# A two-layer graph-attention kernel: VectorE takes over a PSUM copy, ScalarE's normalisation moves up its queue, and each head's mask goes ahead of its sum

## The chip, the cores and the metric

One core of a Trainium2 chip (trn2) runs the kernel. The metric is the device time of one launch in microseconds (us), as the median of a few runs. Each core has TensorE (PE, with its weight loads shown apart as PEld), VectorE (DVE), ScalarE (ACT), GpSimd (POOL) and SyncE (SP). Every engine works its own instruction queue in order, and the queues meet only at semaphores, which this kernel places by hand.

## The reference, cut to what matters

```python
def layer1(x, adj, W, a):                       # x: (8, 1024, 128)
    h = x @ W
    s1, s2 = h @ a[:128, 0], h @ a[128:, 0]
    e = leaky_relu(s1[:, :, None] + s2[:, None, :], 0.2)
    att = softmax(where(adj > 0, e, -9e15))
    return elu(att @ h)
def layer2(x, adj, W, a_src, a_dst, beta_tilde, W_out):   # 8 heads of 16
    xp = einsum('bnd,hdf->bhnf', x, W)
    e = leaky_relu((xp . a_src)[..., :, None] + (xp . a_dst)[..., None, :], 0.2)
    e = e + softplus(beta_tilde) * log(adj + 1e-6)
    h = softmax(where(adj > 0, e, -inf)) @ xp
    return merge_heads(h) @ W_out.T
x = layernorm(x + layer1(x, adj, ...))
x = layernorm(x + layer2(x, adj, ...))
```

There are 8 batches of 1024 nodes with 128 features; the adjacency is 1024 x 1024 and shared. A row of it that is empty makes the softmax uniform, so the kernel adds the column sum of `h` (or `xp`) for such rows.

## The kernel before, in words

The nodes lie as 8 tiles of 128 partitions. The mask, transposed, stays on chip as `Gt` in 8 bits with the value EDGE = 0.125 for an edge, and `GtN` is its negative.

**Layer 1** is a software pipeline over the batches (`l0_steps`): step b on each engine does the products of batch b, the scores of batch b+1, the front (transposes, `x @ W`) of batch b+2, and for batches b-1 and b-2 what follows. Steps 2 to 5 are a hardware loop of two steps a turn. In such a step

- **ScalarE** does `score_terms` (three small `bd`, then `Rb`, L504), eight `Pt` (L512) with copies in between (`copy_h` after chunk 1, `elu` after 2, `copy_x1T` after 3, `copy_proj` after 5), then `copy_xT` (L486), `copy_es` (L534), `tables` (L572 to L575) and `normalise` (L543, eight instructions).
- **VectorE** does the column sum of `h` in three bf16 parts (`front_sums`, L720 to L726, on one partition), eight score chunks (L776) with `finish` (L817 to L785) before chunk 2 and `proj` (L831 to L842) before chunk 4, then `front_max` (L743, L745), `table_max` (L848), `front_terms` (L751 to L756), `tables` (L859 to L861) and `divide` (L796 to L810).
- **TensorE** does the attention products in eight tiles (L1080, and three small matmuls L1082 that add the three column-sum parts for empty rows). Between them stand: after tile 0 the transposes of `x1` (L1090), after tile 3 the layer-2 projection (L1096, L1098), after tile 4 the transposes of `x` (L1038), after tile 5 the front (L1047, L1049) and the transpose of the small tables (L1103), after tile 6 the spreads of two maxima (L1109, L1056), after tile 7 the spread of `s1` (L1065).
- **GpSimd** does `rsqrt_shift` (L406 to L409), the four tiny operations that give `normalise` its scale and shift.

The layer-2 projection lies in PSUM (`HH`). ScalarE's `copy_proj` (L525, three instructions) copies it to `xp`; it waits for `ed_ok`, the end of VectorE's `proj`, and TensorE's next front waits for `xp_ok`, the end of the copy.

**Layer 2** runs 64 heads, numbered n = 8b + h. A head needs, for each of 8 tiles, a comparison `C` (ScalarE does 5 to 7 of the 8 chunks, L561, VectorE the rest, L905), the mask `Hm` (VectorE, L915), the values `V` (GpSimd, three operations, L438, L444, L445), 136 matmuls (L1209 to L1213) and the sum of three parts (`parts`, VectorE, L942). VectorE's order in one turn is compare(n+1), parts(n-2), mask(n). TensorE's head n waits for mask(n), for V(n) and for parts(n-2), which frees its PSUM. GpSimd's values(n) waits for VectorE's compare(n-1). After head 1 of a batch comes `combine` (L953 to L956) of the batch before, after head 5 its statistics, after head 7 `normalise1` (L975).

Of the kernel before, what the change touches and what calls it, by code (L numbers as in the profile page):

```python
# [5 lines left out]
BF16 = mybir.dt.bfloat16  # L6
# [32 lines left out]
ACT_H, ACT_ELU, ACT_X1T, ACT_PROJ = 1, 2, 3, 5  # L39
# [27 lines left out]
def gnn_kernel(nc, x, adj, w0, a0, w1, a_src, a_dst, beta, w_out, out):  # L67
    ctx = ExitStack()
    with ctx:
# [12 lines left out]
        ones_col = sb("ones_col", [P, 1], BF16)  # L82
# [13 lines left out]
        csr = sb("csr", [1, D])  # L96
        crow0 = [sb(f"crow0{q}", [P, 3, D + 1], BF16) for q in range(2)]
# [76 lines left out]
        cs0_ps = HH[0:1, 2, 260:388]  # L174
# [191 lines left out]
        def _(pool):  # L366
# [6 lines left out]
            pool.memset(ones_col[:], 1.0)  # L373
# [6 lines left out]
            pool.wait_ge(set_lnk, 4)  # L380
            for q in range(2):
                pool.memset(crow0[q][0:1, 0, D:D + 1], float(N))
                pool.memset(hA[q][:, :, D:D + 1], 1.0)
# [3 lines left out]
            pool.memset(emptyb[:], 0.0).then_inc(pad_ok, 1)  # L387
# [25 lines left out]
            pool.wait_ge(set_lnk, 5)  # L413
# [11 lines left out]
            def values(b, h):  # L425


                n = b * H + h
                vl.begin(n)
                if h == 0:  # L430
                    pool.wait_ge(xp_ok, b + 1)
                    pool.wait_ge(bexp_ok, b + 1)
                if not (isinstance(b, int) and n < 4):
                    pool.wait_ge(hd_ps, n - 3)
                if not (isinstance(b, int) and n < 1):
                    pool.wait_ge(ccmp_v, n)
# [26 lines left out]
        def _(act):  # L463
# [114 lines left out]
            def step(b, q, _):  # L578
                if is_last(b):
                    elu(b - 1)  # L580
                    copy_x1T(b - 2)
                    copy_proj(b - 2)
                    copy_es(b - 2)
                    tables(b - 2)
                    normalise(b - 1, 1 - q)
                    compare(0, 0)
                    copy_x1T(b - 1)
                    compare(0, 1)
                    copy_proj(b - 1)
                    copy_es(b - 1)  # L590
                    return
# [5 lines left out]
                if not before(b, 2):  # L597
                    between[ACT_X1T] = lambda: copy_x1T(b - 2)
                    between[ACT_PROJ] = lambda: copy_proj(b - 2)
# [77 lines left out]
        def _(dve):  # L677
# [35 lines left out]
            def empty_rows():  # L713
                dve.wait_ge(deg_ps, 1)
                dve.wait_ge(pad_ok, 1)
                v.tensor_scalar(emptyb[0:1, :], OUT[0:1, 0:2, :].rearrange("p k n -> p (k n)"), 0.0, EDGE, ALU.is_equal, ALU.mult).then_inc(empty_ok, 1)
# [42 lines left out]
            def front_sums(b, q):  # L759
# [6 lines left out]
                cr = crow0[q][0:1, :, 0:D]  # L766
                three_parts(cl, cs0_ps, csr[:], cr[:, 0], cr[:, 1], cr[:, 2]).then_inc(hh_rd, 1)
# [55 lines left out]
            def proj(b):  # L823
# [10 lines left out]
                if is_first(b):  # L834
# [3 lines left out]
                            csr[:].rearrange("o (h f) -> o h f", h=H), *c3,  # L838
                            lambda: v.tensor_reduce(m8, edn, AX.X, ALU.max)).then_inc(ed_ok, 1)
# [24 lines left out]
            def step(b, q, half):  # L864
                if is_last(b):
                    finish(b - 1, 1 - q, half + q - 1)
                    proj(b - 2)
# [4 lines left out]
                    proj(b - 1)  # L872
# [10 lines left out]
                if not before(b, 2):  # L883
                    between[DVE_PROJ] = lambda: proj(b - 2)
# [94 lines left out]
            def l1_batch(b):  # L979


                for h in range(1, H + 1):
# [9 lines left out]
                    mask(bb, hh)  # L992
                    if is_first(b):
                        if h == T_FINISH:
                            finish(BS - 1, 1, BS // 2 - 1)
                        if h == T_PROJ + 1:
                            proj(BS - 1)
# [24 lines left out]
        def _(pe):  # L1022
# [18 lines left out]
            def front(b, q):  # L1041
# [5 lines left out]
                mm(cs0_ps, csx[q][:], W0[:, 0:D], start=True, stop=True)  # L1047
# [21 lines left out]
            def products(b, q, t0, t1):  # L1069
# [7 lines left out]
                for t in range(t0, t1):  # L1077
# [3 lines left out]
                    for k in range(3):  # L1081
                        last = mm(o, emptyb[:, t * P:(t + 1) * P], crow0[q][:, k, :], start=False, stop=k == 2)  # L1082
# [29 lines left out]
            def step(b, q, half):  # L1112

                if is_last(b):
# [9 lines left out]
                    pe.wait_ge(es_ok, b - 1)  # L1124
                    pe.wait_ge(edp_ok, b - 1)
# [57 lines left out]
            for k in range(2):  # L1183
                for c in range(NT):
                    last = mm(OUT[0:1, k, :], ones_col[:], Gt[:, c, k * 512:(k + 1) * 512],
# [105 lines left out]
```

## Time and profile before

| | us |
|---|---|
| median of 3 runs | 750.16 (749.52 to 750.65) |
| the profiled execution | 750.62 |
| its span | 748.8 |
| busy PE / DVE / ACT / POOL | 609.7 / 598.7 / 565.5 / 334.6 |

Times of the trace are counted from the start of the span. The profiled execution has 1.8 us outside its span and lies 0.46 us above the median. Busy times are averages over stages with different limits: layer 1 runs to about 286 us, layer 2 from there, and some 27 us are the end of the last batch.

### The profile page before, as it was taken

The numbers are of one execution on the slowest core, as the hardware profiler recorded it, in microseconds if no ns is written. First come the engines' busy times: TensorE is split into PE (matmuls) and PEld (weight loads), VectorE is DVE, ScalarE is ACT, GpSimd is POOL, SyncE is SP. The second block draws the span as 40 slices with busy tenths as digits, with TensorE's granted clock in tenths as the row PEclk, the third lists the DMA queues.
The fourth block names the chain that finished last, engine by engine and source line by source line (L and its number), as shares of the span: only waits on it lengthen the run. The fifth ranks groups of instructions, "written<-read, shape, count | busy, mean of one in ns | idle before, by whom it ended". The sixth has DMA issues, their size and how long they took to land.

```text
span 748.8 us, 25067 instructions
## 1 busy us (share of the span) xinstructions
PE 609.7 (81%) x10740; PEld 582.7 (78%) x10740; DVE 598.7 (80%) x991; ACT 565.5 (76%) x666; POOL 334.6 (45%) x264
## 2 busy tenths in 40 slices
PE   4659898878888767569899797897996996997983
PEld 3539797877878767569899797897996996997982
DVE  4755866748567728977999999999999999999873
ACT  2726964756748589659999999899799699799800
POOL 5000301202022420666677677576775676767800
PEclk9569999989999989898999899899899898999997
DMA  6600030311302322123325224224223224224020
GB/s 234 176 0 1 2 85 3 85 32 54 86 2 59 113 91 88 32 79 125 107 75 163 67 87 144 88 69 136 89 88 116 89 88 134 92 80 131 3 59 28
DMA packets 57064, 61.45 MB, mean 82 GB/s; under 512 B 5760, under 2 KB 47744, under 8 KB 56960
## 3 DMA queue, kind: packets, MB, share of 16 engines
q1 hardware_dynamic: 39200, 50.90, 21.2%
q10 hardware_dynamic: 17760, 8.95, 4.4%
q8 instruction: 92, 1.51, 0.8%
q14 instruction: 12, 0.10, 0.0%
HBM read 50.66 MB, written 8.65 MB: 79 GB/s over the span
## 4 chain that ended last, share of the span: by engine, by line
PE 40%; DVE 29%; ACT 15%; issue 9%; POOL 4%; DVEq 1%; DMA 1%; SPq 0%; POOLq 0%; ACTq 0%
PE HH L1211 8%; DVE Hm L915 7%; ACT Pt L512 7%; PE OUT L1211 7%; DVE C L905 7%; PE HH L1213 4%; PE OUT L1080 4%; PE OUT L1213 4%; PE HH L1049 3%; DVE Pt L776 3%; DVE Sb L942 2%; DVE yout L975 2%; POOL V L444 2%; ACT x1b L543 2%; DVE stats L781 1%
## 5 line engine op out<-in xcount | busy, mean ns | idle before, releaser
L561 ACT ACTIVATE C<-srow,cmpq 128x1024 uint8<-128x1024 f32 x363 | 379.0, 1137 | 1.7 <-PE OUT L1082 1.0
L444 POOL TENSOR_TENSOR V<-V 128x272 f32<-128x272 f32 x64 | 160.0, 2500 | 5.0
L1211 PE MATMUL HH<-V,Hm 128*128 128x102 bf16 x2048 | 149.4, 218 | 0.0
L915 DVE SCALAR_TENSOR_TENSOR Hm<-C,Gt 128x2048 int32<-128x2048 int32 x64 | 146.1, 2283 | 1.7 <-PE OUT L1082 1.7
L1211 PE MATMUL OUT<-V,Hm 128*128 128x102 bf16 x2048 | 143.1, 212 | 0.0
L1080 PE MATMUL OUT<-hA,Pt 128*128 128x129 f32 x1024 | 130.9, 282 | 6.8 <-DVE hp L800 6.8
L905 DVE TENSOR_SCALAR C<-srow,cmpq 128x1024 uint8<-128x1024 f32 x149 | 135.1, 952 | 0.1
L1080 PEld LDWEIGHTS OUT<-hA,Pt 128*128 128x128 f32 x1024 | 124.6, 198 | 8.3 <-issue 6.2
L406 POOL TENSOR_TENSOR nmean<-zeros,mv 128x8 f32<-128x8 f32 x8 | 7.5, 944 | 250.5 <-DVE mv L785 250.5
L1211 PEld LDWEIGHTS HH<-V,Hm 128*128 128x128 fp8e4 x2048 | 118.0, 101 | 0.0
L1211 PEld LDWEIGHTS OUT<-V,Hm 128*128 128x128 fp8e4 x2048 | 112.5, 98 | 0.1
L1213 PE MATMUL HH<-V,GtN 128*128 128x51 bf16 x2048 | 99.7, 190 | 9.2 <-issue 9.2
L1213 PE MATMUL OUT<-V,GtN 128*128 128x51 bf16 x2048 | 95.4, 187 | 0.0
L438 POOL TENSOR_TENSOR V<-xp,BD 128x272 f32 (+1 forms) x64 | 45.4, 710 | 106.5 <-DVE C L905 84.3
L776 DVE SCALAR_TENSOR_TENSOR Pt<-Pt,bd,Gt 128x1024 f32<-128x1024 f32 x64 | 78.2, 1272 | 15.3 <-ACT Pt L512 15.3
L1213 PEld LDWEIGHTS HH<-V,GtN 128*128 128x128 fp8e4 x2048 | 82.4, 99 | 0.0
L1213 PEld LDWEIGHTS OUT<-V,GtN 128*128 128x128 fp8e4 x2048 | 78.7, 97 | 0.0
L512 ACT ACTIVATE Pt<-Rb,bd 128x1024 f32<-128x1024 f32 x64 | 75.7, 1236 | 0.4
L1209 PE MATMUL HH<-csum,emptyb 128*128 (+1 forms) x256 | 54.4, 213 | 24.4 <-POOL V L445 24.4
L1209 PE MATMUL OUT<-csum,emptyb 128*128 (+1 forms) x256 | 53.3, 208 | 16.1 <-DVE Hm L915 12.3
L445 POOL TENSOR_TENSOR V<-V 128x272 f32<-128x272 f32 x64 | 62.4, 974 | 5.0
L1209 PEld LDWEIGHTS HH<-csum,emptyb 128*128 128x128 bf16 x256 | 25.3, 99 | 34.8 <-issue 34.8
(151 smaller groups left out, 767.5 us busy)
## 6 DMA issues: line engine op xcount, KB each, us to landing
srow<-es_scratch SPq DMA_DIRECT2D x64, 512.0 KB, 3.9
xin<-in_x_dram SPq DMA_DIRECT2D x8, 512.0 KB, 6.0
Pt<-in_adj_dram SPq DMA_DIRECT2D x8, 512.0 KB, 5.4
xres<-in_x_dram SPq DMA_DIRECT2D x8, 512.0 KB, 5.7
xres<-x_scratch ACTq DMA_DIRECT2D x8, 512.0 KB, 6.9
out_dram<-yout ACTq DMA_DIRECT2D x8, 512.0 KB, 4.6
x_scratch<-x1b SPq DMA_DIRECT2D x7, 512.0 KB, 3.7
cmpq<-cmps SPq DMA_DIRECT2D x16, 32.0 KB, 3.5
```

The costliest lines, as they stand in the source:

```text
L438: vl.link(pool.tensor_tensor(v[:, :, :, 0].rearrange("p t (k f) -> p t k f", k=2), xp[:, :, bass.ds(n, 1), :].to_broadcast([P, NT, 2, KW]) ...
L444: vl.link(pool.tensor_tensor(w[:, :, 1], w[:, :, 0], hi[:, :, 0], ALU.subtract))
L445: pool.tensor_tensor(w[:, :, 2], w[:, :, 1], hi[:, :, 1], ALU.subtract).then_inc(V_ok, 1)
L512: a.activation(Pt[q][:, c, :], Rb[:], ACT.Relu, scale=bd[q][:, c:c + 1], bias=bd[q][:, 2 * NT + c:2 * NT + c + 1]).then_inc(relu_ok, 1)
L561: last = a.activation(C[h % NC][:, c, :], srow[h % 4][:], ACT.Sigmoid, scale=STEEP, bias=cmpq[h // 4][:, h % 4, 0, c:c + 1])
L776: v.scalar_tensor_tensor(Pt[q][:, c, :], Pt[q][:, c, :], bd[q][:, NT + c:NT + c + 1], Gt[:, c, :].bitcast(U8), ALU.add, ALU.mult).then_inc ...
L905: last = v.tensor_scalar(C[h % NC][:, c, :], srow[h % 4][:], cmpq[h // 4][:, h % 4, 1, c:c + 1], None, ALU.is_gt)
L915: v.scalar_tensor_tensor(Hm[h % 2][:].rearrange("p t n -> p (t n)").bitcast(I32), C[h % NC][:].rearrange("p t n -> p (t n)").bitcast(I32), ...
L1080: mm(o, Pt[q][:, c, t * P:(t + 1) * P], hA[q][:, c, :], start=c == 0, stop=False)
L1209: mm(o, emptyb[:, t * P:(t + 1) * P], csn, start=True, stop=False)
L1211: mm(o, Hm[h % 2][:, c, t * P:(t + 1) * P], hi[:, c, :], start=False, stop=False)
L1213: last = mm(od, GtN[:, c, t * P:(t + 1) * P], hi[:, c, W3 // 2:], start=False, stop=c == NT - 1)
```

## The change

1. `copy_proj` leaves ScalarE in layer 1. VectorE's `proj(b, copies)` makes the three copies itself, in the middle of its chain of small operations, and raises `xp_ok`. Only the last batch's copy, which falls in layer 2, stays on ScalarE.
2. ScalarE's `normalise` moves from the end of the step to right behind `copy_xT`, ahead of `copy_es` and `tables`. TensorE's `transpose_x1` waits for `es_ok` and `edp_ok` in every step.
3. The three column-sum parts stand on the partitions 0, 32 and 64 of one tile, and `emptyb` has three rows to match, so that one matmul a tile takes the place of three. `front_sums` works on 65 partitions and has five instructions in place of four; its PSUM source and the degree count are made on 128 partitions.
4. In layer 2 VectorE's order is compare(n+1), mask(n), parts(n-2), and GpSimd's values(n) waits for mask(n-2) in place of compare(n-1).

```diff
-        cs0_ps = HH[0:1, 2, 260:388]
+        cs0_ps = HH[:, 2, 260:388]
...
-            pool.memset(ones_col[:], 1.0)
+            pool.memset(ones_sq[:], 1.0)
...
+            pool.memset(part_rows[:], 0.0).then_inc(set_lnk, 1)
+            pool.wait_ge(set_lnk, 5)
+            for k in range(3):
+                pool.memset(part_rows[32 * k:32 * k + 1, :], EDGE).then_inc(set_lnk, 1)
+                pool.wait_ge(set_lnk, 6 + k)
...
-            pool.memset(emptyb[:], 0.0).then_inc(pad_ok, 1)
+            pool.memset(idle_v[:], 0.0).then_inc(pad_ok, 1)
...
-                if not (isinstance(b, int) and n < 1):
-                    pool.wait_ge(ccmp_v, n)
+                if not (isinstance(b, int) and n < 2):
+                    pool.wait_ge(hm_ok, n - 1)
...
                 if is_last(b):
                     elu(b - 1)
                     copy_x1T(b - 2)
-                    copy_proj(b - 2)
+                    normalise(b - 1, 1 - q)
                     copy_es(b - 2)
                     tables(b - 2)
-                    normalise(b - 1, 1 - q)
                     compare(0, 0)
                     copy_x1T(b - 1)
                     compare(0, 1)
-                    copy_proj(b - 1)
                     copy_es(b - 1)
                     return
...
                     between[ACT_X1T] = lambda: copy_x1T(b - 2)
-                    between[ACT_PROJ] = lambda: copy_proj(b - 2)
...
                     copy_xT(b + 2, q)
+                if not is_first(b):
+                    normalise(b - 1, 1 - q)
                 if not before(b, 2):
                     copy_es(b - 2)
                     tables(b - 2)
-                if not is_first(b):
-                    normalise(b - 1, 1 - q)
...
-                cr = crow0[q][0:1, :, 0:D]
-                three_parts(cl, cs0_ps, csr[:], cr[:, 0], cr[:, 1], cr[:, 2]).then_inc(hh_rd, 1)
+                cr = crow0[q]
+                cl.link(v.tensor_copy(cr[0:65, 0:D], cs0_ps[0:65]))
+                cl.link(v.tensor_tensor(csr[0:65, :], cs0_ps[0:65], cr[0:65, 0:D], ALU.subtract))
+                v.tensor_copy(cr[32:33, 0:D], csr[32:33, :])
+                cl.link(v.tensor_copy(cmid[64:65, :], csr[64:65, :]))
+                v.tensor_tensor(cr[64:65, 0:D], csr[64:65, :], cmid[64:65, :], ALU.subtract).then_inc(hh_rd, 1)
...
+            def max_and_values(b, edn, copies):
+
+                v.tensor_reduce(m8, edn, AX.X, ALU.max)
+                if copies:
+                    for t in range(0, NT, 3):
+                        w = min(3, NT - t)
+                        last = v.tensor_copy(xp[:, t:t + w, bass.ds(b * H, H), 0:DH],
+                                             HH[:, t // 3, 0:w * (D + 2 * H)].rearrange("p (t w) -> p t w", t=w)[:, :, 0:D]
+                                             .rearrange("p t (h f) -> p t h f", h=H))
+                    last.then_inc(xp_ok, 1)
...
-                            lambda: v.tensor_reduce(m8, edn, AX.X, ALU.max)).then_inc(ed_ok, 1)
+                            lambda: max_and_values(b, edn, copies)).then_inc(ed_ok, 1)
...
+                    mask(bb, hh)
                     if h >= 2:
                         parts(b, h - 2)
                     elif not is_first(b):
                         parts(b - 1, H - 1)
-                    mask(bb, hh)
...
-                mm(cs0_ps, csx[q][:], W0[:, 0:D], start=True, stop=True)
+                mm(cs0_ps, csx[q][:].to_broadcast([P, P]), W0[:, 0:D], start=True, stop=True)
...
-                    for k in range(3):
-                        last = mm(o, emptyb[:, t * P:(t + 1) * P], crow0[q][:, k, :], start=False, stop=k == 2)
+                    last = mm(o, emptyb[:, t * P:(t + 1) * P], crow0[q][:], start=False, stop=True)
...
                 pe.wait_ge(R_ok, fronts)
+                if not is_first(b):
+                    pe.wait_ge(es_ok, b)
+                    pe.wait_ge(edp_ok, b)
```

## Rows read from the trace of the kernel before

**Rows 1.** Chain that ended last, one front and two score stages: start us, us, what.

```profile
68.09 1.98 PE HH L1049 x16
...
100.78 1.03 ACT Rb L504
...
228.74 1.03 ACT Rb L504
```

**Rows 2.** Windows, steps 2 to 5: window, length, PE PEld DVE ACT POOL, PEclk, DMA, GB/s.

```profile
100.78:228.74 127.96, 106.47 (x883) 100.98 (x883) 87.40 (x235) 80.35 (x140) 17.19 (x16) 0.93 0.15 40
```

**Rows 3.** ScalarE's timeline, one step: start us, us, what, [idle before <-releaser].

```profile
189.07 0.27 ACT L534 ACTIVATE es_row<-XT 64x128 f32<-64x128 f32 x1 [4.30 <-PE XT L1103]
192.54 0.35 ACT L572 ACTIVATE Dexp<-edp,lp 128x64 f32<-128x64 f32 x1 [3.20 <-DVE esm L861]
...
193.56 3.17 ACT L543 ACTIVATE x1b<-hp,nshift,rstd 128x128 f32<-128x128 f32 x8
...
197.34 1.02 ACT L504 ACTIVATE Rb<-XT 128x1024 f32<-128x1024 f32 x1
...
205.84 2.37 ACT L512 ACTIVATE Pt<-Rb,bd 128x1024 f32<-128x1024 f32 x2
212.03 1.15 ACT L525 ACTIVATE xp<-HH 128x384 f32 x3 [3.81 <-DVE csum L726]
```

**Rows 4.** VectorE's timeline, the same step.

```profile
188.93 0.24 DVE L743 COPY s<-HH 128x12 f32<-128x12 f32 x2 [3.77 <-PE HH L1049]
...
191.29 0.29 DVE L751 TENSOR_REDUCE smax<-XT 128x1 f32<-128x128 f32 x1 [1.60 <-PE XT L1056]
...
199.68 2.48 DVE L776 SCALAR_TENSOR_TENSOR Pt<-Pt,bd,Gt 128x1024 f32<-128x1024 f32 x2 [2.97 <-ACT Pt L512]
...
203.92 1.23 DVE L819 SCALAR_TENSOR_TENSOR hp<-et,hp 128x1024 f32<-128x1024 f32 x1 [0.63 <-ACT et L549]
...
209.85 0.20 DVE L831 COPY edes<-HH 128x48 f32 x1
...
211.95 4.86 DVE L776 SCALAR_TENSOR_TENSOR Pt<-Pt,bd,Gt 128x1024 f32<-128x1024 f32 x4
```

**Rows 5.** TensorE's timeline, the same step.

```profile
191.09 1.95 PE L1080 MATMUL OUT<-hA,Pt 128*128 128x129 f32 x16
192.88 0.34 PE L1082 MATMUL OUT<-crow,emptyb 128*128 128x129 bf16 x3
193.05 1.04 PE L1065 MATMUL XT<-ident,s1p 128*128 128x128 f32 x8
...
206.31 2.23 PE L1098 MATMUL HH<-W,xT 128*128 128x144 f32 x16
...
216.48 0.59 PE L1047 MATMUL HH<-W,csx 128*1 128x128 f32 x2 [3.14 <-ACT xT L486]
```

**Rows 6.** Groups by form, PSUM readers: busy us, mean ns, idle before.

```profile
L975 DVE TENSOR_SCALAR yout<-OUT,mv,rstd 128x128 f32<-128x128 f32 x32 | 10.8, 395 | 0.0
...
L803 DVE TENSOR_TENSOR hp<-OUT,rden 128x768 f32<-128x768 f32 x8 | 7.7, 957 | 0.3
...
L525 ACT ACTIVATE xp<-HH 128x384 f32 x8 | 3.5, 489 | 15.4 <-DVE csum L726 15.4
```

**Rows 7.** GpSimd's timeline, its shift operation in two steps.

```profile
211.78 0.31 POOL L409 TENSOR_TENSOR nshift<-nmean,rstd 128x8 f32<-128x8 f32 x1
...
243.30 4.80 POOL L409 TENSOR_TENSOR nshift<-nmean,rstd 128x8 f32<-128x8 f32 x1
```

**Rows 8.** VectorE's timeline, layer 2.

```profile
500.85 2.89 DVE L905 TENSOR_SCALAR C<-srow,cmpq 128x1024 uint8<-128x1024 f32 x3
...
509.33 1.40 DVE L905 TENSOR_SCALAR C<-srow,cmpq 128x1024 uint8<-128x1024 f32 x2
```

**Rows 9.** Waits, 360 to 700 us: who, for whom, us in total, times, longest.

```profile
PE OUT L1209 <- DVE Hm L915: 12.3, 8, 2.7
```

**Rows 10.** TensorE's timeline, its fourth head.

```profile
315.18 0.24 PE L1209 MATMUL HH<-csum,emptyb 128*128 128x102 bf16 x1 [8.22 <-POOL V L445]
```

More of the change, by code:

```diff
@@ L36 @@
 NC = 4
-ACT_H, ACT_ELU, ACT_X1T, ACT_PROJ = 1, 2, 3, 5
+ACT_H, ACT_ELU, ACT_X1T = 1, 2, 3
 DVE_FIN, DVE_PROJ = 2, 4
@@ L81, in gnn_kernel @@
         identb = sb("identb", [P, P], BF16)
-        ones_col = sb("ones_col", [P, 1], BF16)
+        ones_sq = sb("ones_sq", [P, P], BF16)
+        part_rows = sb("part_rows", [P, 1])
         Gt = sb("Gt", [P, NT, N], FP8)
@@ L95, in gnn_kernel @@
         csum3 = sb("csum3", [P, NH, VW, 3], BF16)
-        csr = sb("csr", [1, D])
-        crow0 = [sb(f"crow0{q}", [P, 3, D + 1], BF16) for q in range(2)]
+        csr = sb("csr", [P, D])
+        cmid = sb("cmid", [P, D], BF16)
+        crow0 = [sb(f"crow0{q}", [P, D + 1], BF16) for q in range(2)]
         BD = sb("BD", [P, NT, NH, 2])
@@ L379, in _ @@
                 pool.memset(crow0[q][:], 0.0).then_inc(set_lnk, 1)
-            pool.wait_ge(set_lnk, 4)
+            pool.memset(part_rows[:], 0.0).then_inc(set_lnk, 1)
[3 more added lines that the diff above has]
+                pool.wait_ge(set_lnk, 6 + k)
             for q in range(2):
-                pool.memset(crow0[q][0:1, 0, D:D + 1], float(N))
+                pool.memset(crow0[q][0:1, D:D + 1], float(N))
                 pool.memset(hA[q][:, :, D:D + 1], 1.0)
@@ L412, in _ @@
             pool.memset(csum3[:], 0.0).then_inc(set_lnk, 1)
-            pool.wait_ge(set_lnk, 5)
+            pool.wait_ge(set_lnk, 9)
             pool.memset(csum3[0:1, :, VW - 1, 0], float(N)).then_inc(pad_ok, 1)
@@ L715, in empty_rows @@
                 dve.wait_ge(pad_ok, 1)
-                v.tensor_scalar(emptyb[0:1, :], OUT[0:1, 0:2, :].rearrange("p k n -> p (k n)"), 0.0, EDGE, ALU.is_equal, ALU.mult).then_inc(empty_ok, 1)
+                v.tensor_scalar(emptyb[:], OUT[:, 0:2, :].rearrange("p k n -> p (k n)"), 0.0, part_rows[:, 0:1],
+                                ALU.is_equal, ALU.mult).then_inc(empty_ok, 1)
             def three_parts(links, src, rest, hi, mid, lo, after_hi=None):
@@ L821, in finish, with proj @@
                 nl.end()
-            def proj(b):
+            def max_and_values(b, edn, copies):
[7 more added lines that the diff above has]
+                    last.then_inc(xp_ok, 1)
+            def proj(b, copies):
                 pl.begin(b)
@@ L837, in proj @@
                 three_parts(pl, cs1_ps.rearrange("o (h f) -> o h f", h=H),
-                            csr[:].rearrange("o (h f) -> o h f", h=H), *c3,
-                            lambda: v.tensor_reduce(m8, edn, AX.X, ALU.max)).then_inc(ed_ok, 1)
+                            csr[0:1].rearrange("o (h f) -> o h f", h=H), *c3,
+                            lambda: max_and_values(b, edn, copies)).then_inc(ed_ok, 1)
                 v.tensor_scalar(
@@ L866, in step @@
                     finish(b - 1, 1 - q, half + q - 1)
-                    proj(b - 2)
+                    proj(b - 2, True)
                     table_max(b - 2)
@@ L871, in step @@
                     compare(0, 1)
-                    proj(b - 1)
+                    proj(b - 1, True)
                     table_max(b - 1)
@@ L883, in step @@
                 if not before(b, 2):
-                    between[DVE_PROJ] = lambda: proj(b - 2)
+                    between[DVE_PROJ] = lambda: proj(b - 2, True)
                 scores(b + 1, 1 - q, between)
@@ L996, in l1_batch @@
                         if h == T_PROJ + 1:
-                            proj(BS - 1)
+                            proj(BS - 1, False)
                         if h == T_PROJ + 2:
@@ L1123, in step @@
                     products(b, q, 4, PE_LAST)
-                    pe.wait_ge(es_ok, b - 1)
-                    pe.wait_ge(edp_ok, b - 1)
                     transpose_x1(b - 1, BS)
@@ L1184, in _ @@
                 for c in range(NT):
-                    last = mm(OUT[0:1, k, :], ones_col[:], Gt[:, c, k * 512:(k + 1) * 512],
+                    last = mm(OUT[:, k, :], ones_sq[:], Gt[:, c, k * 512:(k + 1) * 512],
                               start=c == 0, stop=c == NT - 1)
```

## The prediction

> **What bounds the kernel now.** I read the chain that ended last first, to cut the run into stages, then the windows of each stage, then the engines' timelines of one step, and last the waits. The reader is to see in the chain that each layer-1 step hangs on ScalarE's `Rb`: it starts at 100.78 in step 2 and at 228.74 in step 6, so steps 2 to 5 take 127.96 us, 31.99 us each [rows 1]. In that window no engine is full: of 127.96 us VectorE is busy 87.4 and ScalarE 80.35, TensorE 106.5 [rows 2]. Nobody is the bound; the step is a ring of waits, and that is where an edit of the order can pay.
>
> The ring, counted from `Rb` at 197.34: ScalarE's chunks 4 and 5 end at 10.8 (208.2). Then it stands 3.81 us before `copy_proj`, which waits for VectorE's `proj` [rows 3]. `proj` starts at 12.51, behind `finish` and chunks 2 and 3, and its successor starts at 14.61 (209.85 and 211.95) [rows 4]. Chunks 6 and 7 and `copy_xT` come behind that copy, so TensorE's front starts only at 216.48, after 3.14 us of idling [rows 5]. A front after such an idle runs at the low clock: VectorE waits 3.77 us for it [rows 4]. The same sixteen instructions took 1.98 us at 68.09 [rows 1], at the full clock. Then come the two maxima, `tables`, `normalise` and the next `Rb`. Late things are ScalarE's sixth chunk and all behind it, through one wait.
>
> Layer 2 has two balanced engines: the chain changes between VectorE and TensorE within each batch, and TensorE's stops for a mask are small, 12.3 us in 8 waits over 340 us [rows 9].
>
> **Part 1, the copy moved to VectorE.** ScalarE loses a 3.8 us wait and three instructions of 1.36 us (two of 0.489 [rows 6], one shorter). VectorE gains three copies of 384, 384 and 256 columns out of PSUM, which the trace has nowhere. From below: `hp<-OUT` moves 768 columns in 0.957 us [rows 6], so 1024 columns can't be below about 1.0, and a share of 1.25 per 1000 gives 1.28. From above: eight pieces as dear as `yout<-OUT`, 0.395 us for 128 columns [rows 6], give 3.16. The copies are long like the first, so I take 1.25.
>
> Now the step with the new order, in us after its `Rb`:
> - ScalarE: chunks 4 and 5 end at 10.8, 6 and 7 at 13.05 (2.25 more), with no wait between.
> - TensorE: tiles, transposes and projection. A product tile takes 193.05 - 191.09 = 1.96 [rows 5]; with one small matmul where three were, some 0.11 less, 1.85. Tile 0 is released by `divide` and ends at 2.4, `x1` transposes 3.3, tiles 1 to 3 8.9, projection (0.3 and 2.1) 11.3, tile 4 13.15, transposes of `x` 14.1. `copy_xT` therefore ends at 15.2, tile 5 at 15.95, and the front runs 15.95 to 18.3 at the full clock, with no idle ahead of it.
> - VectorE: `proj` starts at 12.51 as before, lasts 2.10 + 1.25, so chunk 4 starts at 15.86; four chunks at 4.85 end at 20.7 [rows 4]. The front was there at 18.3. **VectorE now sets the end**, by 2.4 us.
> - `front_max` and `table_max` take 0.76 (188.93 to 189.69), TensorE's two spreads 0.4: 21.9. From there to `edp_ok` 1.25 (191.29 to 192.54): 23.15. ScalarE's `tables` 1.1, the three `bd` 0.6: next `Rb` at 24.9. TensorE's tile 7 and the spread of `s1` (1.85 and 0.95) end at 24.7, just inside. `divide` and `front_sums` end some 2.45 after the next `Rb`, when chunk 0 wants to start at 2.34; a 0.6 us wait for `elu` behind it takes that up [rows 4].
>
> So 24.9 in place of 31.99. Steps 2 to 5 all have this form: 127.96 - 99.6 = **28.4 us less**.
>
> Step 6 and the last step gain no more. The mid-step wait goes there too, but two more `proj` of 1.25 each and the unchanged table load and `compare(0, 0)` on ScalarE refill it. I count 0, with -1.5 to +1.5.
>
> A page would price the copies otherwise. The Trainium skill, VectorE: DVE Perf Modes, section The TRN2 errata, gives PSUM to SBUF as 120 cycles and one per column at 0.96 GHz, an estimate of 1.44 us for the three; the step would be 0.2 us longer and the total 0.8 us higher. No row here has such a copy.
>
> **Part 2, `normalise` next to `copy_xT`.** It takes 3.1 us of ScalarE (193.56 to 196.73) [rows 3]. Before, it stood between `tables` and the next `Rb`, on the ring. Now it runs from 15.2 to 18.3, while ScalarE would wait for `es` and for `edp_ok` at 23.15; the cover is 4.8 us. Its condition is that GpSimd's `nshift` is in time: `mv` ends at 10.24, and the four operations took to 212.1, that is 14.8. The last one took 0.31 us when it started just ahead of VectorE's chunk 4, and 4.80 us when it fell beside those chunks [rows 7]. `proj` is 1.25 us longer now, so it should slip in ahead, by 1.1 us. On SP the store of `x1` stands behind the store of `es`; `es` comes 3 us later in the order of ScalarE, but both are there long before 23, and nothing waits for them within the step. The new waits of `transpose_x1` are for the step before and cost nothing.
>
> **Part 3, the column sums.** The 0.11 us a tile counts only where tiles are on the ring: two tiles each in steps 0 and 1, 0.4 us less. Later it is hidden. `front_sums` has one more instruction, some 0.15 us, hidden by the wait for `elu`. The wider weight loads stand behind 512-column matmuls, once in the run: 0. GpSimd's setup gains four tiny fills and loses one of 0.94 us: 0.
>
> **Part 4, layer 2's order.** Head n on TensorE waits for mask(n) and for parts(n-2). These are neighbours in VectorE's queue before and after, and both need the end of head n-2. Exchanging them leaves the later of the two where it was: 2.2 + 0.92 us after the same start. So the 12.3 us [rows 9] stay, unless ScalarE's share is late, and no mask waits for it now. What the gate of GpSimd does is seen in the compares. Beside GpSimd's operations a compare takes 1.15 us, else 0.74: the three at 500.85 take 2.89, the two at 509.33 1.40 [rows 8]. Before, the values started 0.2 us after compare(n-1), lay against the sum and the mask, and their tail hit two compares. Now they start 0.2 us after mask(n-2), the first operation lies beside the sum, the other two beside the next two compares. Again two are hit. I take 0 in the steady batches, with -4 to +4 for 8 batches. One place changes: TensorE's fourth head waits 8.22 us for values behind the late `rsqrt_shift` [rows 10]. With the mask 0.9 us earlier there, GpSimd's two first value operations escape it: 0.7 us less.
>
> A rule speaks against this part. The Trainium skill, SBUF — State Buffer, section Who interferes with whom, says that a VectorE operation with two SBUF inputs shuts GpSimd's reads out whole and the other way round, whoever starts first. By it `combine` would collide with two value operations where it met one and a tail before, a cost of up to 0.9 us a batch, or 6 us if all of it were on the chain. VectorE stands idle shortly behind `combine`, so I keep 0.
>
> **Sum**, against the profiled execution: 750.6 - 28.4 - 0.4 - 0.7 = 721.1; it lies 0.46 above the median, so 720.7, and I say 721.
>
> **The rivals.**
> - *The copies or GpSimd cost more* (0.17). At 3.16 us the copies add 1.9 us to five steps: 730. If GpSimd's shift falls beside VectorE's chunks, `normalise` starts at 20.9, `tables` end at 25.4 and `Rb` comes at 26.0: 1.1 us a step, 725. For it: 4.80 us once [rows 7]. Against: the longer `proj`.
> - *The ring closes elsewhere* (0.12). If TensorE were to stay at the low clock through the products, each step would be bound by it, about 28.5 us: 735. Against: its largest idle in the new step is 1.3 us, and idles of that size are followed by full-speed tiles now.
> - *The order in layer 2 pays as well* (0.12). If parts(n-2) is mostly there ahead, the mask 0.9 us earlier frees the 8 waits: up to 12.3 us, 709. Against: the sum stands behind the mask.
> - *Slower than before* (0.03). The gate makes GpSimd hit every VectorE compare of layer 2. About half of 149 are clear now; 0.41 us on 74 is 30.7 us of VectorE's time. All of it must be on the chain to decide, and more than 29.5 us; VectorE has idle time in each batch.
> - *The copy was hidden anyway* (0.01): 750.
>
> **How the numbers follow.** The forecast as worked out has 0.55. From 0.7 us lower for shorter copies to the 730 of the dear ones, and half way to each of the others, gives 712 to 731 for 8 in 10. A difference of 0.2% is about what a measurement of this kernel can tell from none. Faster by more 0.96, within 0.01, slower 0.03.
>
> **What would show it.** After: `Rb` to `Rb` at 25 us in steps 2 to 5; no stop of ScalarE ahead of chunk 6; fronts of 2 us; VectorE's wait ahead of `front_max` gone; the three copies at 1.25 together; `normalise` waiting little for GpSimd; the layer-2 batch still near 54 us from mask to mask. Wrong would make it a step above 28 us, or a batch of layer 2 that moved by over 1 us.

## The result: 5.1% faster, by 28 us in the loop of layer 1 and 11 us in layer 2, with 3 us lost between them

| | before | after |
|---|---|---|
| median | 750.4 us (749.52 to 750.92, 4 runs) | 713.5 us (710.39 to 715.05, 4 runs) |
| ratio, 95% interval | | 0.949 [0.946, 0.9519] |
| the profiled execution, its span | 750.62, 748.8 us | 715.05, 713.3 us |
| busy PE / DVE / ACT / POOL | 609.7 / 598.7 / 565.5 / 334.6 | 594.9 / 606.5 / 558.3 / 234.4 |

The forecast was 721 us in a range of 712 to 731. The medians differ by 36.9 us, 7.4 more than the 29.5 forecast. The two profiled spans differ by 35.5 us, and this is where they lie:

| stretch | before | after | less | forecast |
|---|---|---|---|---|
| start to `Rb` of step 2 | 100.78 | 100.73 | 0.05 | 0.4 |
| steps 2 to 5 | 127.96 | 100.08 | 27.88 | 28.4 |
| `Rb` of step 6 to the first mask of layer 2 | 57.38 | 60.54 | -3.16 | 0 |
| first mask to TensorE's stop ahead of head 2 of batch 1 | 80.78 | 81.25 | -0.47 | 0.7 |
| from there to the end | 381.9 | 370.7 | 11.2 | 0 |

The range held, near its lower end. Two rows were not foreseen: a loss of 3.2 us where the pipeline of layer 1 drains, and a gain of 11.2 us in layer 2.

**Layer 1.** The chain that ended last, of the kernel after (start us, us, what). The steps are 25.06, 25.01, 25.04 and 24.97 us, where [rows 1] gave 31.99.

```profile
100.73 1.03 ACT Rb L510
...
125.79 1.04 ACT Rb L510
...
150.80 1.03 ACT Rb L510
...
175.84 1.03 ACT Rb L510
200.81 1.03 ACT Rb L510
```

The windows of steps 2 to 5 and of the stretch to the first mask (window, length, PE PEld DVE ACT POOL, granted clock, DMA, GB/s). The first answers to [rows 2]: VectorE's 91 us (87 before) now stand in a window of 100 in place of 128, and TensorE is at its full clock (2.4 GHz) throughout.

```profile
100.73:200.81 100.08, 91.71 (x800) 88.06 (x800) 90.75 (x246) 75.90 (x128) 16.58 (x16) 1.00 0.24 63
200.81:261.35 60.54, 47.29 (x359) 44.56 (x359) 38.85 (x116) 38.16 (x59) 10.29 (x14) 0.89 0.22 65
```

ScalarE's timeline of the step that starts at 175.84 (start us, us, what, idle before). It answers to [rows 3].

```profile
184.34 4.63 ACT L518 ACTIVATE Pt<-Rb,bd 128x1024 f32<-128x1024 f32 x4
190.22 1.02 ACT L492 ACTIVATE xT<-XT 128x1024 f32<-128x1024 f32 x1 [1.25 <-PE XT L1057]
...
191.24 3.18 ACT L549 ACTIVATE x1b<-hp,nshift,rstd 128x128 f32<-128x128 f32 x8
194.32 0.26 ACT L540 ACTIVATE es_row<-XT 64x128 f32<-64x128 f32 x1
199.07 0.35 ACT L578 ACTIVATE Dexp<-edp,lp 128x64 f32<-128x64 f32 x1 [4.50 <-DVE esm L880]
```

Chunks 4 to 7 run as one group of four. The stop of 3.81 us ahead of the sixth chunk is gone, `normalise` starts right behind `copy_xT`, and ScalarE's only long wait is the one for VectorE's small tables.

VectorE's timeline, the same step, answers to [rows 4]:

```profile
188.34 0.20 DVE L850 COPY edes<-HH 128x48 f32 x1
...
189.53 1.33 DVE L837 COPY xp<-HH 128x384 f32 x3
190.79 0.26 DVE L729 CAST csum<-csr 1x128 f32 x1
...
191.66 4.86 DVE L784 SCALAR_TENSOR_TENSOR Pt<-Pt,bd,Gt 128x1024 f32<-128x1024 f32 x4
196.44 0.22 DVE L747 COPY s<-HH 128x12 f32<-128x12 f32 x2
```

The copies move the start of what follows by 190.79 - 189.53 = 1.26 us. `front_max` (L747) now starts with no wait right behind chunk 7, where it had waited 3.77 us for the front. TensorE's and GpSimd's side of it answers to [rows 5] and [rows 7]: one small matmul a tile, a front of 1.95 us at the full clock with nothing idle ahead of it, and a shift of 0.20 us that slips in before the chunks.

```profile
189.15 1.04 PE L1057 MATMUL XT<-ident,xin 128*128 128x128 f32 x8
190.03 1.95 PE L1099 MATMUL OUT<-hA,Pt 128*128 128x129 f32 x16
191.81 0.22 PE L1100 MATMUL OUT<-crow,emptyb 128*128 128x129 bf16 x1
191.87 0.44 PE L1066 MATMUL HH<-W,csx 128*128 128x128 f32 x2
192.15 1.95 PE L1068 MATMUL HH<-W,xT 128*128 128x130 f32 x16
```

```profile
190.28 0.20 POOL L415 TENSOR_TENSOR nshift<-nmean,rstd 128x8 f32<-128x8 f32 x1
```

**Layer 2.** TensorE runs batches 1 to 6 in a hardware loop, which jumps back five times. In the kernel before, its timeline behind a jump back reads:

```profile
518.97 0.36 PE L1213 MATMUL OUT<-V,GtN 128*128 128x51 bf16 x8
522.63 0.22 PE L1209 MATMUL HH<-csum,emptyb 128*128 x1 [3.29 <-POOL V L445]
522.68 0.55 PE L1211 MATMUL HH<-V,Hm 128*128 128x102 bf16 x8
523.07 0.36 PE L1213 MATMUL HH<-V,GtN 128*128 128x51 bf16 x7
525.26 0.20 PE L1213 MATMUL HH<-V,GtN 128*128 128x51 bf16 x1 [1.84 <-issue]
...
525.35 0.88 PE L1211 MATMUL HH<-V,Hm 128*128 128x102 bf16 x8
```

There is a first stop of 3.29 us at the start of head 1, then sixteen matmuls, then a second stop of 1.84 us in the middle of a group that waits for no semaphore ("issue"). The eight `Hm` matmuls behind it take 0.88 us where they took 0.55, because the granted clock is at its lower level there (0.50, which is 1.2 GHz): from about 523.3, the beginning of the second stop, for 6.8 us. In after it is low for 3.4 us (496.2 to 499.5), with no second stop, so a fall does not need one. I had not read this place before I predicted.

The view puts the first stop down to GpSimd's `V`, which had ended at 521.94, 0.69 us before TensorE went on. In after, the same view names nothing ("issue"). That it is no wait for GpSimd, the kernels without a loop show below. The same place after:

```profile
491.33 0.36 PE L1232 MATMUL OUT<-V,GtN 128*128 128x51 bf16 x8
494.79 0.22 PE L1228 MATMUL HH<-csum,emptyb 128*128 x1 [3.09 <-issue]
494.84 0.55 PE L1230 MATMUL HH<-V,Hm 128*128 128x102 bf16 x8
495.23 0.36 PE L1232 MATMUL HH<-V,GtN 128*128 128x51 bf16 x8
```

Only the first stop is left. The waits of TensorE from 360 to 700 us (who, for whom, us in total, times, longest) of before and of after say it in sum; the first fence's last line is the second stop, and the other kernel has none. [Rows 9] had shown one line of this view alone.

```profile
PE HH L1209 <- POOL V L445: 16.2, 5, 3.5
...
PE HH L1213 <- issue: 9.2, 5, 2.4
```

```profile
PE HH L1228 <- issue: 17.4, 5, 3.8
PE OUT L1228 <- DVE Sb L961: 9.2, 7, 2.5
```

From the first stop of one batch to that of the next is the batch's time: before (627.9 - 411.9) / 4 = 54.0 us, after (594.6 - 387.3) / 4 = 51.8 us. "Batch" below is this number; in the kernels without a loop it is counted between the waits ahead of head 2. The prediction had named a batch that moved by over 1 us as a sign that it was wrong, and this one moved by 2.2. The experiments had to say whether the new order of layer 2 made the second stop go, or something else.

### The profile page after: what moved, and what is told of

Its sections match the earlier page's. It is cut to its first block, busy times and chain, and to the rows that moved or that the text cites. A ratio compares the mean times of both kernels' runs of the same rounds, so it can differ in the third digit from the quotient of the medians.

```text
span 713.3 us, 24872 instructions
## 1 busy us (share of the span) xinstructions
PE 594.9 (83%) x10612; PEld 570.0 (80%) x10612; DVE 606.5 (85%) x1020; ACT 558.3 (78%) x645; POOL 234.4 (33%) x268
## 3 DMA queue, kind: packets, MB, share of 16 engines
q8 instruction: 86, 1.41, 0.8%
## 4 chain that ended last, share of the span: by engine, by line
PE 39%; DVE 32%; issue 14%; ACT 11%; POOL 1%; DVEq 1%; DMA 1%; SPq 0%; POOLq 0%; ACTq 0%
PE HH L1230 8%; PE OUT L1230 7%; DVE C L924 6%; ACT Pt L518 6%; DVE Hm L934 6%; DVE Pt L784 5%; PE HH L1232 4%; PE OUT L1232 4%; DVE Sb L961 4%; PE OUT L1099 3%; DVE yout L994 2%; DVE stats L789 2%; PE HH L1119 1%; PE HH L1249 1%; ACT Rb L510 1%
## 5 line engine op out<-in xcount | busy, mean ns | idle before, releaser
L934 DVE SCALAR_TENSOR_TENSOR Hm<-C,Gt 128x2048 int32<-128x2048 int32 x64 | 151.2, 2362 | 15.8 <-PE HH L1232 7.1
L924 DVE TENSOR_SCALAR C<-srow,cmpq 128x1024 uint8<-128x1024 f32 x149 | 130.5, 921 | 0.1
L444 POOL TENSOR_TENSOR V<-xp,BD 128x272 f32 (+1 forms) x64 | 43.6, 681 | 212.8 <-DVE Hm L934 212.8
L451 POOL TENSOR_TENSOR V<-V 128x272 f32<-128x272 f32 x64 | 67.0, 1047 | 5.0
L450 POOL TENSOR_TENSOR V<-V 128x272 f32<-128x272 f32 x64 | 64.1, 1001 | 5.0
```

What stands on the lines that cost most here:

```text
L924: last = v.tensor_scalar(C[h % NC][:, c, :], srow[h % 4][:], cmpq[h // 4][:, h % 4, 1, c:c + 1], None, ALU.is_gt)
L934: v.scalar_tensor_tensor(Hm[h % 2][:].rearrange("p t n -> p (t n)").bitcast(I32), C[h % NC][:].rearrange("p t n -> p (t n)").bitcast(I32), ...
```

## The experiments

Each kernel has a profile and is timed against the kernel before on the same chip; the ratio is to those runs, whose medians were 750.37 to 752.68 us. Line numbers move by a few between kernels.

| kernel | median us (range) | ratio, 95% interval | step 2 to 5, mean | `Rb` of step 6 to first mask | batch | second stops |
|---|---|---|---|---|---|---|
| before | 750.4 | 1 | 31.99 | 57.38 | 54.0 | yes |
| after | 713.5 | 0.949 [0.946, 0.9519] | 25.02 | 60.54 | 51.8 | no |
| before_pad | 738.78 (737.26 to 742.73) | 0.9844 [0.978, 0.9908] | 31.17 | 57.37 | 52.0 | no |
| after_pad | 725.75 (724.22 to 727.03) | 0.9658 [0.9601, 0.9716] | 25.02 | 60.36 | 54.2 | yes |
| order_only | 749.35 (744.64 to 751.8) | 0.9973 [0.9945, 1.0001] | 31.18 | 56.94 | 54.2 | yes |
| colsum_only | 743.36 (740.88 to 746.71) | 0.9873 [0.9829, 0.9916] | 31.73 | 60.89 | 52.4 | no |
| copy_only | 742.5 (741.35 to 744.72) | 0.9861 [0.984, 0.9883] | 28.08 | 63.91 | 54.1 | yes |
| copy_norm | 728.65 (727.46 to 729.86) | 0.9681 [0.9657, 0.9705] | 25.02 | 60.1 | 54.8 | yes |
| no_order | 717.79 (713.91 to 719.92) | 0.9536 [0.9497, 0.9576] | 25.03 | 59.64 | 52.0 | no |
| unroll | 713.24 (710.0 to 715.86) | 0.9493 [0.9428, 0.9558] | 25.02 | 60.3 | 51.4 | no |
| step6 | 710.53 (708.33 to 713.77) | 0.9432 [0.9402, 0.9462] | 25.02 | 57.49 | 51.8 | no |
| step6_unroll | 711.41 (709.53 to 711.65) | 0.9447 [0.9414, 0.948] | 25.02 | 57.48 | 51.4 | no |
| unroll_gate | 710.78 (708.75 to 714.94) | 0.946 [0.942, 0.9501] | 25.02 | 61.13 | 51.3 | no |

**before_pad**: the kernel before, with 32 idle matmuls (64 instructions of TensorE) in the first batch of layer 2, ahead of its loop.

```diff
                     head(b, h)
                     if is_first(b):
+                        if h == 2:
+                            for _ in range(32):
+                                mm(XT[:, 1000:1008], identb[:], identb[:, 0:8], start=True, stop=True)
```

> The kernel before with 32 tiny idle matmuls (64 instructions with their weight loads) on TensorE between its third and fourth head, in a place where it waits 8 us anyway. Nothing else is changed. Theory of the stream: after the jump back of TensorE's layer-2 loop a second stop of 1.4 to 2.4 us comes some 36 instructions into head 1, because the next 16 KB block of instructions has not come yet; 64 instructions more move that border, the second stop goes, the stretch at the low clock halves, a steady batch takes 51.6 in place of 54.1 us, and the run about 740. Theory of the order: the batch became shorter because mask goes ahead of the sum and GpSimd starts later; then this kernel has the batch of 54.1 us and takes 750.

It computes and orders what before does, has work added, and is 11.6 us faster than the 750.37 us beside it. The waits of TensorE from 360 to 700 us are these two alone:

```profile
PE HH L1209 <- POOL V L445: 16.2, 5, 3.5
PE OUT L1209 <- DVE Hm L915: 13.9, 8, 2.7
```

The second stop is gone, and the wait for the mask of [rows 9] is not: 13.9 us. Of the 13.1 us between the two profiled spans (748.8 and 735.7) some 3.3 are layer 1's, which is the same program in both: steps 2 to 5 took 127.96 us in the one and 4 x 31.17 in the other. The ring of before wanders by that much from execution to execution; that of after does not, 25.02 or 25.03 us a step in each profile that has parts 1 and 2. Against the steps of 31.17 us the gain of parts 1 and 2 in these four steps is 24.6 us, and not 27.88.

**after_pad**: the kernel after, with 96 such matmuls (192 instructions) at the same place, as many as part 3 takes out of TensorE's code ahead of the loop (two matmuls with their weight loads in each of 6 x 8 written tiles).

```diff
+                        if h == 2:
+                            for _ in range(96):
+                                mm(XT[:, 1000:1008], identb[:], identb[:, 0:8], start=True, stop=True)
```

> The changed kernel with 96 tiny idle matmuls (192 instructions, as many as the change took out of TensorE's program ahead of the layer-2 loop) in the same place. Theory of the stream: the second stop comes back in all turns, the batch is 54 us again, the run about 724. Theory of the order: 713.5 as the changed kernel, batch 51.6.

It is 12.3 us slower than after, and the second stop is back, as the second of TensorE's waits in the same stretch (its seven include two small ones):

```profile
PE HH L1228 <- issue: 16.5, 5, 3.5
PE HH L1232 <- issue: 9.9, 7, 2.0
PE OUT L1228 <- DVE Sb L961: 9.2, 7, 2.5
```

The place of the loop in TensorE's instruction stream makes or unmakes the second stop, in either kernel. The instruction queue of the page (q8) moves with it: 92 transfers of 16 KB each (1.51 MB) in before and in after_pad, 86 (1.41 MB) in after, 87 (1.43 MB) in before_pad.

The times of these transfers show what each stop waits for. In before, one transfer runs from 519.74 to 520.86, inside the first stop (519.34 to 522.63), and the next from 522.99 to 523.90; the second stop ends 1.36 us after that, at 525.26. In after, the second of these runs from 495.12 to 496.05, and TensorE works on through it. It is so at every jump. In the ten kernels with a loop all 50 first stops have one such transfer inside them and end 1.7 to 1.9 us after its end, however long they are (2.98 to 3.88 us). All 25 second stops, in the five kernels that have them, end 1.2 to 1.6 us after the end of the next transfer, which starts 0.2 to 0.9 us behind the first stop. So both stops end with a transfer of instructions, which is what a TensorE that has run out of instructions would show.

**order_only**: before with part 4 alone.

```diff
-                if not (isinstance(b, int) and n < 1):
-                    pool.wait_ge(ccmp_v, n)
+                if not (isinstance(b, int) and n < 2):
+                    pool.wait_ge(hm_ok, n - 1)
...
+                    mask(bb, hh)
                     if h >= 2:
                         parts(b, h - 2)
                     elif not is_first(b):
                         parts(b - 1, H - 1)
-                    mask(bb, hh)
```

> The kernel before with part 4 alone (mask ahead of parts, GpSimd's gate on the mask). TensorE's program is unchanged. Theory of the stream: batch 54 us, run 750 less about 1 at the fourth head: 749. Theory of the order: batch 51.6, run 739.

No change that can be told from none, and the second stops stay: the order is not what removed them.

**colsum_only**: before with part 3 alone.

```diff
-                    for k in range(3):
-                        last = mm(o, emptyb[:, t * P:(t + 1) * P], crow0[q][:, k, :], start=False, stop=k == 2)
+                    last = mm(o, emptyb[:, t * P:(t + 1) * P], crow0[q][:], start=False, stop=True)
...
```

> The kernel before with part 3 alone (three column-sum rows in one matmul), the part that the prediction costed at 0.4 us less. It takes as many instructions out of TensorE's program as the change does. Theory of the stream: it moves the border of the instruction blocks in the layer-2 loop, the second stop goes, and it alone gives some 11 us: 739. Rival, the part is worth its matmuls only: 750.

It is 9.3 us faster than the 752.68 us beside it, and 4.4 us above the time expected. The steps of layer 1 stay as they were and the batch falls to 52.4: the part that was counted at 0.4 us is the one that pays in layer 2, by the 192 instructions that it takes out. It also loses 3.5 us in steps 6 and 7, without any copy on VectorE.

**copy_only** and **copy_norm**: before with part 1, and with parts 1 and 2.

```diff
                     between[ACT_X1T] = lambda: copy_x1T(b - 2)
-                    between[ACT_PROJ] = lambda: copy_proj(b - 2)
...
+                if copies:
+                    for t in range(0, NT, 3):
...
+                    last.then_inc(xp_ok, 1)
```

> The kernel before with part 1 alone: VectorE copies, normalise stays behind tables. By the prediction's step, tables end at 24.3 after Rb, then 3.1 us of normalise and 0.6 of bd: steps 2 to 5 take 28.1 us each, 15.5 us less; steps 6 and 7 lose some 3 us as in the changed kernel; the second stop in layer 2 stays. Run about 738. Rival, normalise was never on the ring once the copy is gone: steps of 25 us, run about 726.

```diff
                     copy_xT(b + 2, q)
+                if not is_first(b):
+                    normalise(b - 1, 1 - q)
                 if not before(b, 2):
                     copy_es(b - 2)
                     tables(b - 2)
-                if not is_first(b):
-                    normalise(b - 1, 1 - q)
```

> The kernel before with parts 1 and 2. Steps 2 to 5 of 25.1 us, 27.5 less, 3 lost in steps 6 and 7, second stop in layer 2 as before: 726, as the changed kernel with the 192 idle instructions. If the order of layer 2 were worth something, this would be higher than that kernel by as much.

The steps take 28.08 us with the copy moved and 25.02 us with `normalise` moved too. In copy_only ScalarE's timeline shows what part 2 takes away: the eight instructions still stand between the wait for VectorE and the next `Rb`.

```profile
208.56 0.35 ACT L572 ACTIVATE Dexp<-edp,lp 128x64 f32<-128x64 f32 x1 [4.52 <-DVE esm L869]
...
209.60 3.18 ACT L543 ACTIVATE x1b<-hp,nshift,rstd 128x128 f32<-128x128 f32 x8
...
213.39 1.02 ACT L504 ACTIVATE Rb<-XT 128x1024 f32<-128x1024 f32 x1
```

Both totals are above the expectation, by 4.5 and 2.7 us. A loss of some 3 us in the drain of the pipeline (57.38 us in before) was part of it. In copy_only the drain takes 63.91 us, a loss of 6.5, which is 3.5 of the 4.5. In copy_norm it takes 60.1, as expected, and the batch is longer instead, 54.8 us for 54.0; why is open.

**step6**: after, with the copies of steps 6 and 7 back on ScalarE.

```diff
-                    between[DVE_PROJ] = lambda: proj(b - 2, True)
+                    between[DVE_PROJ] = lambda: proj(b - 2, not (isinstance(b, int) and b >= BS - 2))
...
+                    if isinstance(b, int) and b >= BS - 2:
+                        between[5] = lambda: copy_proj(b - 2)
```

> The changed kernel, but in steps 6 and 7 ScalarE makes the copies again, where VectorE has no slack and ScalarE waits. From the Rb of step 6 to the first mask the changed kernel took 60.5 us, the kernel before 57.4. If the loss is VectorE's 1.3 us a copy and the low clock that TensorE falls into while it waits for it, this kernel takes 57 to 58 there and about 710.5 in all. If it is the normalise ahead of the tables, it stays at 713.5.

As expected: 57.49 us to the first mask, 3.05 less than after, and 710.53 us. Part of the loss is the clock. TensorE's timeline in after, where step 6 ends:

```profile
221.75 0.39 PE L1130 MATMUL XT<-ident,m8T 128*128 128x8 f32 x2 [3.06 <-DVE m8T L867]
221.99 2.77 PE L1099 MATMUL OUT<-hA,Pt 128*128 128x129 f32 x16
...
226.62 3.61 PE L1099 MATMUL OUT<-hA,Pt 128*128 128x129 f32 x16 [1.75 <-DVE hp L808]
```

and at the same place in step6:

```profile
222.90 0.39 PE L1132 MATMUL XT<-ident,m8T 128*128 128x8 f32 x2 [2.36 <-DVE m8T L869]
223.14 2.03 PE L1101 MATMUL OUT<-hA,Pt 128*128 128x129 f32 x16
...
226.98 2.02 PE L1101 MATMUL OUT<-hA,Pt 128*128 128x129 f32 x16 [1.75 <-DVE hp L810]
```

With the copies on VectorE the maxima come later and TensorE stands 3.06 us in place of 2.36; its next two tiles take 6.4 us in place of 4.05. The granted clock from 221.7 to 230.3 is 0.60 in after; in step6 it is 1.00 from 223 to 231. The last projection before layer 2 starts 50.38 us after the `Rb` of step 6 in after (251.19), 49.08 in before (277.82), 47.33 in step6 (250.55).

**unroll**: after, with TensorE's loop written out.

```diff
-            with pe.Fori(1, BS - 1) as b:
+            for b in range(1, BS - 1):
```

> The changed kernel with TensorE's layer-2 loop of six batches written out, so that it has no jump. Theory of the stream: the first stop of 3.5 us after each jump goes too, and with it the low clock behind it (some 1.5 us); VectorE's path of 16.4 us from the end of head 4 to head 0 and the 1.1 us wait there stay. Batch about 47 to 48, the run about 690 to 695. If the stop of 3.5 us were a wait for VectorE or GpSimd, the batch would stay at 51.6 and the run at 713.

This expectation failed: the stops of 3.4 us went, and the time did not (713.24 us, a batch of 51.4). TensorE's waits, 360 to 640 us:

```profile
PE OUT L1228 <- DVE Sb L961: 19.6, 11, 2.6
...
PE HH L1228 <- DVE Sb L961: 3.4, 5, 0.7
```

It waits for VectorE's sums in much the same measure as it had waited for its own instructions. The windows of four batches, in before, in after and in unroll, show why:

```profile
411.90:627.90 216.00, 190.93 (x4464) 185.76 (x4464) 204.29 (x253) 201.92 (x196) 148.51 (x105) 0.94 0.31 102
```

```profile
387.30:594.60 207.30, 188.92 (x4464) 184.14 (x4464) 202.12 (x253) 201.60 (x196) 95.27 (x105) 0.96 0.32 106
```

```profile
385.90:591.50 205.60, 188.12 (x4465) 182.81 (x4464) 202.47 (x253) 204.38 (x198) 95.24 (x105) 0.97 0.33 106
```

VectorE and ScalarE are busy for 202 to 204 us in every one of them. In 205.6 us both are all but full. With this work, at these durations, four batches can't take less than some 204 us, 51 a batch.

**no_order**, **step6_unroll** and **unroll_gate**: after with part 4 undone; step6 with the loop written out; unroll with GpSimd's old gate.

```diff
-                if not (isinstance(b, int) and n < 2):
-                    pool.wait_ge(hm_ok, n - 1)
+                if not (isinstance(b, int) and n < 1):
+                    pool.wait_ge(ccmp_v, n)
...
-                    mask(bb, hh)
                     if h >= 2:
                         parts(b, h - 2)
                     elif not is_first(b):
                         parts(b - 1, H - 1)
+                    mask(bb, hh)
```

> The changed kernel with the old order of layer 2 (the sum ahead of the mask, GpSimd's gate back on the comparison); parts 1 to 3 stay. Theory, that the order is worth about 1 us and that the gain in layer 2 comes from where TensorE's loop starts in its instruction stream: 714 us, batches of 51 to 53 us, no second stop of TensorE behind the jump, because the three matmuls a tile of part 3 are gone as before. Rival, that the new order pays once the second stops are gone (it could not be seen with them in the kernel before): 720 us or more, with longer waits of TensorE for the mask.

> The changed kernel with both things that helped or could help: the copies of steps 6 and 7 back on ScalarE, and TensorE's layer-2 loop written out. Theory, that VectorE bounds a batch of layer 2 at 51.2 us and the written-out loop therefore adds nothing: 710.5 us, the first mask 57.5 us after the Rb of step 6, batches of 51 us. Rival, that the two add, because a stop of TensorE costs something in each batch in which VectorE is ahead: 705 us.

> The changed kernel with TensorE's layer-2 loop written out and GpSimd's gate back on the comparison; the mask stays ahead of the sum. Theory, that VectorE is the bound of a batch now and that with the old gate GpSimd's operations lie beside the sum and the mask and meet fewer comparisons: VectorE has up to 1 us a batch less, 706 us. Rival, that GpSimd meets as many comparisons under either gate: 713 us, the comparison's mean 0.92 us as before.

no_order lies 3.8 us above the 714 expected, with an interval that overlaps that of after; its profiled span is 712.4 us, that of after 713.3. The order of layer 2 is worth something between nothing and about 4 us, and these runs don't settle it. Two more pairs bear on it. order_only lies 0.0027 of the time below before, and its interval reaches 1. after_pad lies 0.0023 below copy_norm (725.75 and 728.65 us, with overlapping intervals); it has the order and part 3 more, whose instructions the padding gives back. All three pairs point to a small gain, and none is clear of noise. What its waits show is the part of the prediction that was argued: TensorE waits for whichever of mask and sum VectorE does second. Without part 4 it is the mask, 11.0 us in the stretch from 360 to 700 us, with it the sum, 9.2 us.

```profile
PE OUT L1228 <- DVE Hm L934: 11.0, 7, 2.7
```

step6_unroll went as expected (711.41 us: the two don't add). The kernel unroll_gate has GpSimd's old gate and no loop of TensorE, and there is no stop of 3 us either: ahead of head 1 TensorE waits 0.5 us for VectorE's sum. So the first stop was no wait for GpSimd, although the view of before names it. unroll_gate is 710.78 us, between the two expectations and not to be told from 713; VectorE's comparison has a mean of 907 ns, 925 in unroll. The three fastest versions lie within 0.9 us of one another, at 710.5 to 711.4, and their ratios overlap: step6 (0.9432) is the fastest of all by its median.

## Why the prediction was right, and where it was short

**The ring of layer 1: right, term by term.** Counted from `Rb` at 175.84 (forecast in brackets): `proj` starts at 12.50 (12.51), chunks 6 and 7 of ScalarE end at 13.1 (13.05), `nshift` at 14.6 (14.8), `normalise` starts at 15.4 (15.2), chunk 4 of VectorE at 15.8 (15.86), the front ends at 18.3 (18.3), VectorE's chunks end at 20.7 (20.7), `tables` start at 23.2 (23.15), and the next `Rb` comes at 24.97 (24.9). VectorE sets the end, as said. The tile takes 1.84 us from start to start (1.85), the wait for `elu` fell from 0.63 to 0.37 us and took up what `front_sums` grew by. 27.88 us of 28.4, against the profile from which the forecast was made. That profile had slow steps: 31.99 us, where before_pad and order_only have 31.17 and 31.18 in the same layer-1 program. Against those the gain is 24.6 us, and the 28.4 is high by 3.8. The new step was forecast rightly; the old one was taken from a single execution.

**The copies: 1.26 us, forecast 1.25.** The Trainium skill, VectorE: DVE Perf Modes, section The TRN2 errata, would have them at 1.44 us by its formula; the trace decides for the shorter. The rule that spoke against part 4 (the Trainium skill, SBUF — State Buffer, section Who interferes with whom) would have cost up to 6 us; order_only shows 0.9973 [0.9945, 1.0001], so no such cost. `combine` did not meet more of GpSimd's work either: its mean fell from 1.69 us in before to 1.29 in order_only and in after.

**The rivals.** None of them came about. The copies were not dear, GpSimd's shift was not late in steps 2 to 5, TensorE stayed at the full clock in the ring, and the copy was not hidden. The one that had layer 2 faster had its sign and nearly its size (up to 12.3 us, and it was 11.2) by luck, with the wrong mechanism: it let the new order free the waits for the mask, and order_only has no gain.

**Layer 2, counted at 0: wrong by 11.2 us.** The step that failed is that of part 3, "the 0.11 us a tile counts only where tiles are on the ring". It priced the removed matmuls by their duration and not by their place in the code. The runs showed 192 instructions fewer ahead of the loop, a second stop behind each jump gone, and a batch of 51.8 us in place of 54.0. The sizes fit: with the loop written out TensorE waits 0.68 + 2.56 us a batch for VectorE in that place. The first stop, 3.4 us, uses that up and costs 0.4 (51.8 against 51.4). The second, 9.2 / 5 = 1.84 us, finds nothing left. The lower clock behind it, in which a tile takes 527.51 - 526.40 = 1.11 us in place of 0.63, comes on top. TensorE works 4.8 us at that clock in before and 3.3 in after, which by these two tile times is an estimate of 0.6 us more. Together 2.4 us, where the batch lost 2.2.

**Steps 6 and 7, counted at 0 ± 1.5: a loss of 3.2 us.** "Two more `proj` of 1.25 each" was the right place and half the size. step6 takes 3.05 us of it back, and in its trace both the copies on VectorE (2 x 1.26 us) and the tiles at the lower clock (2.3 us) are gone; how they share the loss was not separated. The drain is also sensitive to things that have nothing to do with the copies: colsum_only loses 3.5 us there, with its 16 product matmuls at 255.19 taking 3.67 us. Why the lower clock falls just there in that kernel is open.

**The fourth head: 0.7 forecast, 1.3 seen, nothing kept.** TensorE's wait of 8.22 us [rows 10] is 6.00, and the head starts 27.76 us behind the first mask (289.11 - 261.35) in place of 29.06. At the stop ahead of head 2 of batch 1 nothing of that is left (81.25 us against 80.78).

```profile
289.11 0.24 PE L1228 MATMUL HH<-csum,emptyb 128*128 128x102 bf16 x1 [6.00 <-POOL V L451]
```

**Steps 0 and 1, 0.4 forecast, 0.05 seen**: this stretch takes 99.2 to 103.1 us among the kernels that share it with after, so one profile can't tell 0.4.

The range held because it was wide enough, not because each term did, and without the gain in layer 2, which it had not counted, the time would have been about 725 us (an estimate, 713.5 + 11.2): 11.2 us were missed one way, and 3.2, 1.2, 0.5 and 0.35 the other (steps 6 and 7, the fourth head, the ring, steps 0 and 1), which leaves the 6.0 us between the forecast 29.5 and the 35.5 of the profiled spans.

## What to carry to other kernels

When no engine is full in a stage, write the ring of waits down with its times and price each edit by what it moves there; a copy that costs VectorE 1.26 us took 3.1 to 3.9 us off each step (from 31.17 or 31.99 to 28.08), and a 3.2 us block that moved to where its engine waited anyway took off 3.1 more. Take the time before from more than one profile where the steps differ from execution to execution. Price what leaves the code by its place too: read TensorE's timeline just behind each loop jump, and if there is a stop that waits for nothing, try a few dozen idle instructions ahead of the loop before believing that another edit helped. Before writing out a loop to save its stops, sum the busy time of the other engines in that window: here they were busy for 97% of it, and a stop of 3.4 us a turn cost 0.4.

## What the runs showed that was not expected

- Behind a jump back of TensorE's loop there is a stop of 3.1 to 3.8 us, in five of five jumps in after; it is gone when the loop is written out.
- Depending on where the loop begins, a second stop of 1.4 to 2.4 us follows, fourteen or sixteen matmuls into the next head. 64 idle instructions took it away from before (750.4 to 738.8 us) and 192 gave it back to after (713.5 to 725.75). It goes with 5 or 6 more instruction transfers of 16 KB in the run (92 against 86 and 87). Each of the 50 first stops ends 1.7 to 1.9 us after the end of one such transfer, each of the 25 second stops 1.2 to 1.6 us after the end of the next. What fills the time from there to TensorE's next matmul, the traces don't show.
- GpSimd's busy time fell by 100 us (334.6 to 234.4) with no effect that can be told: order_only has 241.3 us and a ratio of 0.9973 [0.9945, 1.0001]. Beside VectorE's mask its second value operation had taken 2.50 us on average, and beside the comparisons it takes 1.00 (64 of them, 160.0 and 64.1 us). VectorE's comparison nearly kept its mean (952 and 921 ns), as the count of two hits a turn from [rows 8] had it.
